# Narrow-head attention scores from three bfloat16 pieces of q and k in place of two 32-bit pieces

### What is the reference?

```python
q, k, v = split_heads(xn @ Wq + bq), split_heads(xn @ Wk + bk), split_heads(xn @ Wv + bv)
# in layer 0 only: q, k = _rms(q, g_head), _rms(k, g_head)
scores = jnp.einsum('bhqd,bhkd->bhqk', q, k) * head_dim ** -0.5
# in layer 1 only: scores = where(causal, scores, -inf)
out = jnp.einsum('bhqk,bhkd->bhqd', softmax(scores), v)
x = x + merge_heads(out) @ Wo + bo
```

### Which lines change?

Q and K are stored and loaded as three bfloat16 pieces. A quad stacks six pairs of pieces, (0,0), (0,1), (1,0), (0,2), (2,0), (1,1), and three rows of maxima in place of two: 99 rows with heads of 16. A quad is loaded with 13 transfers in place of 7. Chunks that were kept at 256 columns or more may now be 128 wide. The maxima are cut on VectorE in four steps in place of two, and sent with three transfers in place of two. In `qkv` all q and k projections come first and all values after them (in a0 with the sums of squares between), the pieces have buffers for two groups, ScalarE writes the first two pieces, VectorE makes the rests, and the wait for the first quad's loads moves into `attention`.

```diff
-ROWS = 96
+ROWS, PIECES3 = 99, 3
...
-QUAD_LOADS = 7
+PAIRS = [(0, 0), (0, 1), (1, 0), (0, 2), (2, 0), (1, 1)]
+QUAD_LOADS = 2 * len(PAIRS) + 1
...
-    mrow = 3 * dh
-    for part, row in ((0, 0), (1, dh), (0, 2 * dh)):
-        yield f(Q[row:row + dh, :, :]), q_scr[part, i:i + 1].rearrange("o h p n -> p (o h) n")
...
+    mrow = len(PAIRS) * dh
+    for n, (a, b) in enumerate(PAIRS):
+        rows = slice(n * dh, (n + 1) * dh)
+        yield Q[rows, :, :], q_scr[a, i:i + 1].rearrange("o h p n -> p (o h) n")
+        yield K[rows, :, :], k_scr[b, i:i + 1].rearrange("o h p n -> p (o h) n")
...
# qkv, tensor
-                for b in range(B):
-                    for n in range(PER):
...
+                if rms:
+                    group(project, 0)
+                    for g in range(1, NCH):
+                        group(project, g)
+                        group(sums, g - 1)
+                    for t in range(0, 4):
+                        value(t)
+                    group(sums, NCH - 1)
+                    for t in range(4, NT):
+                        value(t)
+                else:
+                    for g in range(NCH):
+                        group(project, g)
+                    for t in range(NT):
+                        value(t)
# qkv, scalar (without head norm)
+                    for n in range(N):
+                        act.wait_ge(projected, n + 1)
+                        free(act, n)
+                        moved(n, qf[:, n, :])
+                        moved(n, pieces[0][:, slot(n), :]).then_inc(biased, 1)
+                        if n:
+                            second(n - 1)
+                    second(N - 1)
# qkv, vector
-                    dve.tensor_copy(qhi[:, m, :], place).then_inc(cut_hi, 1)
-                    dve.wait_ge(cut_hi, nth(step))
-                    dve.tensor_tensor(qlo[:, m, :], place, f(qhi[:, m, :]), ALU.subtract).then_inc(cut_lo, 1)
+                    dve.tensor_tensor(qf[:, n, :], qf[:, n, :], pieces[0][:, slot(n), :], ALU.subtract).then_inc(rest1, 1)
...
+                    dve.tensor_tensor(pieces[2][:, slot(n), :], qf[:, n, :], pieces[1][:, slot(n), :],
+                                      ALU.subtract).then_inc(cut, 1)
# attention
-        return q0, min(q0, CH - 2 * P)
+        return q0
...
-        Q = [first[0]] + [ph.sb(f"Q{u}", [P, 4, S], F32R) for u in range(1, R)]
-        K = [first[1]] + [ph.sb(f"K{u}", [P, kh, S], F32R) for u in range(1, R)]
+        Q = [first[0]] + [ph.sb(f"Q{u}", [P, 4, S], BF16) for u in range(1, R)]
+        K = [first[1]] + [ph.sb(f"K{u}", [P, kh, S], BF16) for u in range(1, R)]
...
-                    sp.dma_start(f(Q[u][mrow:mrow + 1, :, :]), f(mhi[:, u, :])).then_inc(m_in, 16)
-                    sp.dma_start(f(Q[u][mrow + 1:mrow + 2, :, :]), f(mlo[:, u, :])).then_inc(m_in, 16)
+                    sp.wait_ge(m_ok, nth(number(q)))
+                    for n, part in enumerate(m_parts):
+                        sp.dma_start(Q[u][mrow + n:mrow + n + 1, :, :], part[:, u, :]).then_inc(m_in, 16)
...
-                    wide = max(cols, 2 * P)
-                    pe.matmul(s1[:, bank1(q, n), 0:wide], Q[u][0:ROWS, h, qt * P:(qt + 1) * P],
-                              K[u][0:ROWS, h % kh, kc * CH:kc * CH + wide], start=True, stop=True).then_inc(s1_full, 1)
+                    pe.matmul(s1[:, bank1(q, n), 0:cols], Q[u][0:ROWS, h, qt * P:(qt + 1) * P],
+                              K[u][0:ROWS, h % kh, kc * CH:kc * CH + cols], start=True, stop=True).then_inc(s1_full, 1)
...
-                    ins = pe.matmul(s2[:, bank, first:CH], K[u][0:ROWS, h % kh, kt * P:(kt + 1) * P],
-                                    Q[u][0:ROWS, h, c * CH + first:(c + 1) * CH], start=True, stop=not diagonal(n))
+                    ins = pe.matmul(s2[:, bank, q0:CH], K[u][0:ROWS, h % kh, kt * P:(kt + 1) * P],
+                                    Q[u][0:ROWS, h, c * CH + q0:(c + 1) * CH], start=True, stop=not diagonal(n))
...
-                    dve.tensor_copy(mhi[:, u, :], turned[:, :]).then_inc(mhi_ok, 1)
-                    dve.wait_ge(mhi_ok, nth(i))
-                    dve.tensor_tensor(mlo[:, u, :], turned[:, :], f(mhi[:, u, :]),
-                                      ALU.subtract).then_inc(s1_free, 1)
+                    m1, m2, m3 = (part[:, u, :] for part in m_parts)
+                    dve.tensor_copy(m1, turned[:, :]).then_inc(m_cut, 1)
+                    dve.wait_ge(m_cut, 2 * i + 1)
+                    dve.tensor_tensor(m_rest[:, :], turned[:, :], m1, ALU.subtract).then_inc(s1_free, 1)
+                    dve.wait_ge(s1_free, count1(q, None))
+                    dve.tensor_copy(m2, m_rest[:, :]).then_inc(m_cut, 1)
+                    dve.wait_ge(m_cut, 2 * i + 2)
+                    dve.tensor_tensor(m3, m_rest[:, :], m2, ALU.subtract).then_inc(m_ok, 1)
...
-                    pe.wait_ge(m_in, 32 * (number(q) + 1))
+                    pe.wait_ge(m_in, 16 * PIECES3 * (number(q) + 1))
```

More of the change, by code:

```diff
@@ L406, in set_constant_rows, with qkv @@
     for t, value in zip(buffers, (0.0, 1.0)):
-        pool.memset(t[0:ROWS, :, :].bitcast(F32), value).then_inc(done, 1)
-QUAD_LOADS = 7
+        pool.memset(t[0:ROWS + PIECES3, :, :], value).then_inc(done, 1)
+PAIRS = [(0, 0), (0, 1), (1, 0), (0, 2), (2, 0), (1, 1)]
+QUAD_LOADS = 2 * len(PAIRS) + 1
 def quad_rows(Q, K, q_scr, k_scr, i, dh):
-    mrow = 3 * dh
-    for part, row in ((0, 0), (1, dh), (0, 2 * dh)):
-        yield f(Q[row:row + dh, :, :]), q_scr[part, i:i + 1].rearrange("o h p n -> p (o h) n")
[L420 to L425, removed]
+    mrow = len(PAIRS) * dh
[3 more added lines that the diff above has]
+        yield K[rows, :, :], k_scr[b, i:i + 1].rearrange("o h p n -> p (o h) n")
+    yield Q[mrow:mrow + PIECES3, :, :], Q[ROWS:ROWS + PIECES3, :, :]
+def qkv(nc, name, xn, weight, first, fetched, dh, q_scr, k_scr, k_rows, V, v_cols,
         q_bias=None, k_bias=None, v_bias=None, head_gain=None):
@@ L438, in qkv @@
     qg = P // (4 * dh)
+    rms = head_gain is not None
+    N = nm * NCH
     with Phase(nc, name) as ph:
@@ L441, in qkv @@
         vb = ph.sb("vb", [P, v_cols])
[L442 to L449, removed]
+        qf = ph.sb("qf", [P, N, CH])
+        pieces = [ph.sb(f"q{n}", [P, 2 * nm, CH], BF16) for n in range(PIECES3)]
         pq = ph.psum("pq", [P, 2, CH])
-        pr = ph.psum("pr", [P, nm, CH])
         pv = ph.psum("pv", [P, 2, CH])
-        vectors_in, first_set, fetched = ph.sem("vectors_in"), ph.sem("first_set"), ph.sem("fetched")
-        projected, biased, squared, summed, logged, inverted, headed, cut_hi, cut_lo = (
+        if rms:
+            hg, eps, blocks = ph.sb("hg", [P, 1]), ph.sb("eps", [P, 1]), ph.sb("blocks", [P, P])
+            sq, qn = ph.sb("sq", [P, 2 * nm, CH]), ph.sb("qn", [P, 2 * nm, CH])
+            pr = ph.psum("pr", [P, nm, CH])
+        vectors_in, first_set = ph.sem("vectors_in"), ph.sem("first_set")
+        projected, biased, squared, summed, logged, inverted, headed, cast1, rest1, cast2, cut = (
             ph.sem(n) for n in ("projected", "biased", "squared", "summed", "logged", "inverted", "headed",
-                                "cut_hi", "cut_lo"))
-        stored = [ph.sem(f"stored{m}") for m in range(nm)]
+                                "cast1", "rest1", "cast2", "cut"))
+        stored = [ph.sem(f"stored{n}") for n in range(N)]
         blocked, vmul, vout = (ph.sem(n) for n in ("blocked", "vmul", "vout"))
-        rms = head_gain is not None
         others = []
@@ L465, in qkv, with slot, free @@
             others.append((hg[:, :], head_gain))
-        PER = 2 * nm
+        def slot(n):
+            return n % (2 * nm)
+        def free(eng, n):
+            if n >= 2 * nm:
+                eng.wait_ge(stored[n - 2 * nm], 16 * PIECES3)
         with nc.Block() as block:
@@ L472, in _, with store @@
                     sp.dma_start(dst, src).then_inc(vectors_in, 16)
[L474 to L480, removed]
+                def store(n):
+                    b, u, m = n // (2 * nm), n // nm % 2, n % nm
+                    cs = slice(u * CH, (u + 1) * CH)
+                    rows = P if m < 2 else k_rows
+                    sp.wait_ge(cut, n + 1)
+                    for part, t in enumerate(pieces):
                         if m < 2:
@@ L486, in store @@
                             dst = k_scr[part, quads * b:quads * (b + 1), :, :, cs]
-                        rows = P if m < 2 else k_rows
-                        sp.dma_start(dst.rearrange("g h p n -> (g h p) n"), f(t[0:rows, m, :])).then_inc(stored[m], 16)
+                        sp.dma_start(dst.rearrange("g h p n -> (g h p) n"), t[0:rows, slot(n), :]).then_inc(stored[n], 16)
                 def fetch(i):
                     Q, K = first
-                    for m in (0, 2):
-                        sp.wait_ge(stored[m], 32 + 32 * 2)
+                    for n in (0, 2, nm, nm + 2):
+                        sp.wait_ge(stored[n], 16 * PIECES3)
```

(146 more changed lines are left out.)

91 lines of the change are left out of this document (19 added, 72 removed).

### What does the profiler show before the change?

One profiled execution on the slowest core, in us unless ns is written; L12 is line 12 of the kernel. 1 busy time (PEld: TensorE's weight loads), 2 busy tenths in 40 slices (PEclk: granted clock), 3 DMA queues, 4 the chain that ended last, 5 costly groups with the idle time before them and its releaser, 6 DMA issues. The chain is left out here.

```text
span 2690.3 us, 40342 instructions
## 1 busy us (share of the span) xinstructions
PE 2295.6 (85%) x13236; PEld 1545.2 (57%) x13236; DVE 1690.2 (63%) x4568; ACT 1311.5 (49%) x2682; POOL 387.9 (14%) x420
## 2 busy tenths in 40 slices
PE   3689999996783896693699998897899999999797
PEld 2445555545682775593555555786555555555587
DVE  4588888726455444555577773656777777774555
ACT  2516666765452333363236665323166666667332
POOL 3120000015323003333210001301100000000300
PEclk7759999998895997896769999898699999999899
DMA  2444131003441003252533310101200000100100
GB/s 80 114 109 90 25 49 26 2 3 94 138 136 44 1 0 84 71 171 81 151 49 50 50 26 15 36 0 50 62 18 18 14 15 17 17 18 2 47 1 32
DMA packets 102565, 134.91 MB, mean 50 GB/s; under 512 B 23928, under 2 KB 78712, under 8 KB 102168
## 3 DMA queue, kind: packets, MB, share of 16 engines
q1 hardware_dynamic: 96232, 115.74, 18.9%
q0 software_dynamic: 6144, 16.79, 2.0%
HBM read 84.77 MB, written 51.64 MB: 51 GB/s over the span
## 5 line engine op out<-in xcount | busy, mean ns | idle before, releaser
L990 ACT ACTIVATE a_at_PR<-a_at_s 128x512 f32<-128x512 f32 (+3 forms) x896 | 444.3, 552 | 281.3 <-PE a_at_s L902 214.5
L1015 DVE TENSOR_REDUCE a_at_mxp<-a_at_s 128x1 f32<-128x512 f32 x640 | 405.7, 683 | 76.1 <-PE a_at_s L887 74.8
L990 ACT ACTIVATE b_at_PR<-b_at_s 128x512 f32<-128x512 f32 (+3 forms) x768 | 352.3, 492 | 189.9 <-PE b_at_s L906 128.2
L1012 DVE CUSTOM_DVE_ANT_0 b_at_junk<-b_at_s,b_at_mask 128x128 bf16<-128x128 f32 (+3 forms) x512 | 241.7, 486 | 79.7 <-PE b_at_s L887 76.4
L887 PE MATMUL a_at_s<-a_at_K,a_at_Q 96*128 96x512 f32 (+1 forms) x560 | 234.0, 436 | 1.2 <-DVE a_at_mxp L1012 1.0
L921 PE MATMUL a_at_o<-a_at_PR,a_at_VS 128*32 128x512 f32 (+3 forms) x1792 | 219.6, 562 | 0.0
L902 PE MATMUL a_at_s<-a_at_Q,a_at_K 96*128 96x512 f32 (+2 forms) x560 | 210.4, 394 | 3.9 <-ACT a_at_PR L990 3.6
L1015 DVE TENSOR_REDUCE b_at_mxp<-b_at_s 128x1 f32<-128x512 f32 x256 | 176.3, 689 | 49.3 <-PE b_at_s L887 47.0
L887 PE MATMUL b_at_s<-b_at_K,b_at_Q 96*128 96x512 f32 (+1 forms) x480 | 187.8, 422 | 2.6 <-DVE b_at_mxp L1012 2.3
L887 PE MATMUL a_at_s<-a_K,a_Q 96*128 96x512 f32 (+1 forms) x336 | 153.4, 518 | 33.6 <-SPq L838 31.9
L887 PEld LDWEIGHTS a_at_s<-a_at_K,a_at_Q 96*128 96x128 f32 x560 | 109.9, 200 | 115.4 <-DVE a_at_mxp L1015 67.2
(11 more groups left out here) (354 smaller groups left out, 5124.1 us busy)
## 6 DMA issues: line engine op xcount, KB each, us to landing
m_xb<-xs SPq DMA_DIRECT2D x92, 128.0 KB, 2.2
ys<-m_ysb SPq DMA_DIRECT2D x92, 128.0 KB, 1.7
a_at_Q<-q SPq DMA_DIRECT2D x30, 256.0 KB
a_at_K<-k SPq DMA_DIRECT2D x30, 256.0 KB
xs<-in_moe_w SPq DMA_DIRECT2D x8, 720.0 KB
a_Q<-q SPq DMA_DIRECT2D x18, 256.0 KB
a_K<-k SPq DMA_DIRECT2D x18, 256.0 KB
m_stage<-in_moe_w SPq DMA_DIRECT2D x36, 128.0 KB, 2.4
```

Of the source, the lines that this page charges most:

```text
L990: act.activation(PR[:, n % 4, h, q0:CH], s2[:, bank2(q, n, h), q0:CH], ACT.Exp, scale=scale).then_inc(p_ready, 1)
L1012: dve.tensor_tensor_reduce(junk[:, bank, 0:cols], s1[:, bank, 0:cols], mask[:, CH - cols:CH], 1.0, NEG, ALU.add, ALU.max, to).then_inc(s1_ ...
L1015: dve.tensor_reduce(to, s1[:, bank, 0:cols], AX.X, ALU.max).then_inc(s1_free, 1)
```

### How long did it take before?

| | before |
|---|---|
| time, median of 3 (lowest to highest) | 2696.72 us (2692.47 to 2697.3) |
| profiled execution: its own time / its span | 2692.07 us / 2690.3 us |
| mean granted TensorE clock in the profile | 0.902 of full speed |
| TensorE matmul busy | 2295.6 us (85%), 13236 instructions |
| TensorE weight loads busy | 1545.2 us (57%) |
| VectorE busy | 1690.2 us (63%) |
| ScalarE busy | 1311.5 us (49%) |
| GpSimd busy | 387.9 us (14%) |
| DMA moved | 134.91 MB |

### What happened to the run time?

The kernel now needs 4.2% less time.

| | before | after |
|---|---|---|
| time, median (lowest to highest), us | 2695.05 (2692.47 to 2697.3), 4 runs | 2578.76 (2577.39 to 2579.84), 4 runs |
| ratio to before, 95% interval | | 0.9576, 0.9562 to 0.9591 |
| span of the profiled execution, us | 2690.3 | 2575.6 |
| mean granted TensorE clock | 0.902 | 0.905 |
| TensorE matmul busy, us | 2295.6 | 2164.4 |

The kernel became 116 us faster; 2585 us had been forecast. The windows of after, same columns as the earlier trace rows: in the stage without a mask TensorE is still full and VectorE has come up to 45 of 50 us; in the masked stage TensorE now has gaps.

A forecast was written before the change was run, and what follows sets the result against it. The prediction took TensorE to set the pace in the three narrow-head attention stages. Its terms, 26 + 108 − 15 = 119 us, of which it counted 112, gave 2585 us, range 2540 to 2645.

The forecast's parts named there:

- TensorE sets the pace, and weight loads that aren't hidden are its slack: Narrow-head attention: TensorE limits; without a mask, halved weight loads save 0.22 us a unit, 26 us over eight quads.
- Masked quads lose 5 us each, 108 us in all: Masked attention: each 35.3 us quad gets 5 us shorter; 24 quads give 120 us, less a tenth, 108.
- narrow matmuls save 0.85 us a quad: Masked attention: sixteen 256-column matmuls a quad become 128 wide, 0.85 us, within the 5 us expected.
- The longer chain of maxima costs 15 us: Attention: two more VectorE steps and a third transfer cost about 1.2 us a quad, partly exposed, 15 us.
- The projection stage comes out at zero, ±10: Projection stage: it gains overlap and loses ScalarE time, together put at zero, ±10 us.

### Why was the prediction right in its sum, and which of its terms were not?

The main cause is the type of the score operands. Holding two pieces of q, k and the maxima as bfloat16 in the kernel before, with nothing else changed, took 2541.69 us, 152 us less than before; the whole change took 2578.76 us, 116 us less. Of the type's gain 126 us lie in the three attention stages, where TensorE had been busy 49.9 of 50 us in the stretches read, and 24 us in the projection stages. The rest of the change gives 37 us back, about 25 in the projection stages and 12 in the masked attention.

**TensorE sets the pace, and weight loads that aren't hidden are its slack: right, with a second half that was not foreseen.** A 32-bit load of 128 columns was recorded with 189 to 223 ns, a bfloat16 one with 98. Without a mask, a unit of eight 512-column scores and a product fell from 3.06 to 2.83 us, 0.23 where 0.22 was forecast; the stage fell by 25.5 us where 26 was (eight times the forecast's own 3.5 us a quad would be 28). Half of the 0.23 is the load behind the product: from first to second score it was 0.34 us, with the second score starting 0.04 us after its load had ended, and it is now 0.22. The other half is a step that the prediction didn't have, 0.233 to 0.217 us at each of the other scores. What makes this half isn't shown: in the masked stage a 32-bit score took 0.23 to 0.24 us even where the next load was a bfloat16 one.

The Trainium skill, page "TensorE: Matmul & The Clock Gate", section "Weight-path perf modes — Fast Weight Load (FWL) and DoubleRow", has a faster weight load that the compiler switches on by itself when there are 128 weights and the type isn't FP32, measured at about twice the speed. The trace agrees with the ratio, 189 to 223 ns against 98; whether this mode makes the difference, no run here shows. The Trainium skill's section "Back-to-back issue gap" on that page gives a matmul of 512 columns alone about 216 ns at the full clock, and one in a stream of weight loads and matmuls about 131 ns. The trace has such a stream and agrees with the first figure: bfloat16 scores take 0.217 us at granted clock 1.00, and float32r ones were above it.

**Masked quads lose 5 us each, 108 us in all: right for everything but the placement.** The masked stages fell by 87.5 us (31.3 and 56.2); a quad fell by 3.9 us in the smaller and 3.5 in the larger. The mechanism, that short matmuls hide even less of the loads, shows in the trace: behind a 128-column mask matmul a 512-column score took 0.32 us to the next start and now takes 0.22. But the change does one thing more, which the prediction left out. Its list of widths also feeds the reckoning that places the next quad's first scores between this quad's second ones. With the changed attention and the old placement the masked stages took 799.3 us, 109.9 less than before, with quads 4.8 and 4.4 us shorter (4.5 and 3.9 of it from the type alone); so the new placement alone costs 22 us, which is the whole miss of this term. In 415 us of the larger stage TensorE had 11.0 us of gaps, 4.6 with the old placement, though VectorE did no less work there; 7.1 of the 11.0 us are waits for VectorE's maxima, and with the old placement none is listed. These gaps are about half of the 1.0 us a quad; the records of matmuls overlap, so shorter waits don't show. Halving the columns of each VectorE maximum, at the new placement, took the quads of the larger stage from 31.9 to 29.8 us. So VectorE's steps do hold TensorE up, although VectorE was busy only 40 of 50 us; what they would still cost at the old placement wasn't run. In the stage without a mask the same edit gave only 0.6 us of 46.5.

**Within this, narrow matmuls save 0.85 us a quad: about half of it.** With 128-column matmuls and the old placement a quad of the larger masked stage took 30.9 us; with matmuls widened to 256 and the old placement 31.4; with 128 and the new placement, the change as made, 31.9. The narrow matmuls are worth 0.5 us a quad, the new placement costs 1.0.

**The longer chain of maxima costs 15 us: wrong.** With two pieces of the maxima, two VectorE steps and two transfers the kernel took 2578.36 us, the same. The chain was hidden (a quad lost 0.1 us without it).

**The projection stage comes out at zero, ±10: right, as the sum of two larger terms.** Three stages took 181.3 us before and 182.1 after. With the type alone they took 157.1. The pieces then have half the bytes, and VectorE's waits at the end of the three stages, when the stores and the first loads had to land, fell from 32.6 to 7.7 us, which is the whole gain. The third piece took this back. Two pieces in the new stage took 161.3 us, three in the old stage 216.9. So the new stage isn't the loss but what kept it small: cut on VectorE alone, in the old stage, the third piece cost 60 us, in the new one 21. The prediction had set "gains overlap" against "loses ScalarE time" and saw neither the bytes nor the price of a third piece.

That the number came so close is in part luck. The forecast summed to 119 us, of which it counted 112, and the kernel gained 116. Two errors nearly cancelled, 22 us for the placement that it left out and 15 us for a chain that costs nothing, and the projection's zero is a gain of 24 us less a loss of 25. What was right on its own is the gain of the attention stages from the type and the widths: 25.5 us for the 26 forecast, and, without the new placement, 109.9 for 108.

### What carries over to other kernels?

Where TensorE is full with short matmuls that each load new weights, try 16-bit operands even if the columns stream no faster; read the pitch from start to start, and the first matmuls behind each change of shape. Undo a bundled change part by part: here the type alone was worth 152 us and the company it came in cost 37, a part of it (the third piece) being the price of finer scores and another (the placement) buying nothing. From these parts, as an estimate, the changed kernel with the old placement would take 22 us less, about 2556 us; it wasn't run. When a list of sizes also steers a schedule, change the sizes and the schedule one at a time.

### What did the runs show of the hardware?

A weight load's record isn't its price. Bfloat16 loads are recorded with 98 ns each, yet 128-column matmuls, each with a new load, started 0.05 to 0.06 us apart.

The price of a 32-bit load depends on what runs ahead of it. Behind a 128-column matmul a 512-column float32r score took 0.32 us to the next start, in a row of such scores 0.233; in bfloat16 it took 0.22 in both places.

An engine that is busy 80% of the time can still hold another one up, and the order of the work decides how much. With the same maxima to take, TensorE had 11.0 us of gaps in 415 us under one placement of the first scores and 4.6 under another, and a masked quad took 31.9 or 30.9 us. In the even stream of the stage without a mask VectorE was busy 45 of 50 us, and halving its maxima gave only 0.6 us of 46.5.
